# Grouped channel layers on pairs of whole images with 64x64 matmul tiles

### What is the reference?

```python
# x: (64, 64, 112, 112)
def _L0_conv_ref(x, weight, bias, offsets):      # each channel c shifted by offsets[c] = (dh, dw), |dh|, |dw| <= 3
    x_padded = jnp.pad(x, ((0, 0), (0, 0), (P, P), (P, P)))
    sampled = x_padded[:, c_idx[:, None, None], h_idx[:, :, None], w_idx[:, None, :]]
    return jnp.einsum('bchw,co->bohw', sampled, weight) + bias[None, :, None, None]

def _L1_conv_ref(x, weights):                    # w_full: (64, 64), 8 entries a row
    return jnp.einsum('oc,bchw->bohw', w_full, x)

x = x + _L0_conv_ref(_gn(x), L0_conv_weight, L0_conv_bias, L0_conv_offsets)
x = x + _L1_conv_ref(_gn(x), L1_conv_weights)
```

### What was edited?

Two images are worked on side by side: a partition holds the whole plane (12,544 elements) of one channel, channels of one image on partitions 0 to 63 (LOW) and of the other on 64 to 127 (HIGH). A core has 4 pairs instead of 8 images. Every large matmul becomes products of 64x64 tiles. Layer 1 has two for a piece, each from its own half to its own half. Layer 0 has four for a piece: x itself goes through a 64x64 identity into PSUM, two products, and the product with the gathered data is accumulated on it, two more. The gathered data of an image lies on the other half of the partitions, so that these two products go from LOW to HIGH and from HIGH to LOW. They are issued after the following group's identity or layer 1 products, piece by piece. VectorE then reads PSUM alone, subtracts a bias and sums.

Loads, gathers and stores go in seven chunks of 1,792 columns, all alike. There are three pair buffers instead of five image buffers, and one buffer of shifted data, reused chunk by chunk. A chunk of the fourth pair is loaded as soon as the store from its place has landed, and the next store is issued behind that load. The statistics have twin forms for the two halves.

```diff
+PAIRS = IMAGES // 2
+PLANE = H * W
 PIECE = 4 * W
-PIECES = HALF // PIECE
+PIECES = PLANE // PIECE
 GROUP_PIECES = 2
 GROUP = GROUP_PIECES * PIECE
-GROUPS = HALF // GROUP
-CHUNK_GROUPS = ((0, 2), (2, 4), (4, 6), (6, 7))
-CHUNKS = len(CHUNK_GROUPS)
-IMAGE_BUFS = 5
-SHIFT_BUFS = 2
+GROUPS = PLANE // GROUP
+CHUNK_GROUPS = 2
+CHUNK = CHUNK_GROUPS * GROUP
+CHUNK_PIECES = CHUNK // PIECE
+CHUNK_ROWS = CHUNK // W
+CHUNKS = PLANE // CHUNK
+PAIR_BUFS = 3
 SLOTS = 3
-LAYER1_AFTER = [(0,) * GROUPS, (0, 0, 0, 0, 2, 1, 1)] + [(0, 0, 1, 2, 2, 1, 1)] * (IMAGES - 3) \
-    + [(0, 0, 1, 0, 0, 2, 0)]
-STATS_PIECES = [(0, 0, 0, 1, 2, 2, 2), (2, 4, 1, 2, 5, 0, 0)] + [(1, 0, 2, 5, 6, 0, 0)] * (IMAGES - 3) + [(0,) * GROUPS]
-PIECES_BETWEEN = (1, 2)
-LAYER1_BETWEEN = 2
-LAST_STATS_AFTER, LAST_ROOT_AFTER = 2, 3
+LOW, HIGH = slice(0, C), slice(C, P)
+LAYER1_AFTER = [(0,) * 14, (1,) * 11 + (0,) * 3, (0,) * 3 + (1,) * 11, (1,) * 14]
+LAYER1_BETWEEN = 3
...
+STATS_AFTER = [(0, 0, 0, 0, 2, 2, 0, 0, 2, 2, 0, 0, 2, 2), (2, 2, 2, 2, 2, 2, 2, 2, 3, 3, 3, 3, 0, 0),
+               (2, 2, 2, 2, 2, 2, 2, 2, 3, 3, 3, 3, 0, 0), (0,) * 14]
+STATS_BETWEEN = (4, 4)
+GATHER_AFTER = 4
+LAST_STATS_AFTER = 1
...
+        pairs = [sb(f"pairs{b}", [P, PLANE]) for b in range(PAIR_BUFS)]
+        shifted = [sb(f"shifted{j}", [P, CHUNK]) for j in range(CHUNKS)]
...
+            def load(n, j):
+                if n >= PAIR_BUFS:
+                    sp.wait_ge(stored[n % PAIR_BUFS][j], 16 * pair_uses(n - PAIR_BUFS))
+                elif n == PAIR_BUFS - 1 and j == 0:
+                    sp.wait_ge(w1_placed, 1)
+                sp.dma_start(pair(n)[:, chunk_span(j)], x_pairs[n, :, chunk_span(j)]) \
+                    .then_inc(x_loaded[n % PAIR_BUFS][j], 16)
+            def store(n, j):
+                sp.wait_ge(l1_evacuated, n * GROUPS + (j + 1) * CHUNK_GROUPS)
+                sp.dma_start(out_pairs[n, :, chunk_span(j)], pair(n)[:, chunk_span(j)]) \
+                    .then_inc(stored[n % PAIR_BUFS][j], 16)
...
+                    load(n, j)
+            for n in range(PAIR_BUFS, PAIRS):
                 for j in range(CHUNKS):
-                    sp.wait_ge(stored[b][j], 16 * len(range(b, IMAGES, IMAGE_BUFS)))
+                    store(n - PAIR_BUFS, j)
+                    load(n, j)
+            for n in range(PAIRS - PAIR_BUFS, PAIRS):
+                for j in range(CHUNKS):
+                    store(n, j)
...
+            for n in range(PAIRS):
                 pool.wait_ge(index_ready, n + 1)
-                if n > 0:
-                    pool.wait_ge(x_loaded[n % IMAGE_BUFS][0], 16 * image_uses(n))
-                for j, (first, end) in enumerate(CHUNK_GROUPS):
-                    if n >= SHIFT_BUFS:
-                        pool.wait_ge(l0_filled, (n - SHIFT_BUFS) * GROUPS + end)
+                pool.wait_ge(x_loaded[n % PAIR_BUFS][GATHER_AFTER], 16 * pair_uses(n))
+                for j in range(CHUNKS):
+                    if n > 0:
+                        pool.wait_ge(l0_filled, (n - 1) * GROUPS + (j + 1) * CHUNK_GROUPS)
                     nc.gpsimd.indirect_dma_start(
-                        shift_buf(n)[:, chunk_span(j)], None, x_elements,
-                        bass.IndirectOffsetOnAxis(ap=index[:, n, first:first + 1], axis=0)) \
-                        .then_inc(gathered[n % SHIFT_BUFS][j], 16)
+                        shifted[j][:], None, x_elements,
+                        bass.IndirectOffsetOnAxis(ap=index[:, n, j:j + 1], axis=0),
+                        bounds_check=SHARE + 2 * HALO - 1, oob_is_err=False).then_inc(gathered[j], 16)
...
+            then(V.tensor_tensor(gather_shift[:], flat_shift[:], to_other[:], ALU.add))
...
-                V.scalar_tensor_tensor(group(image(n), g), products_in(slot_of(0, t)), bias0[:, n % 2, :],
-                                       group(image(n), g), ALU.add, ALU.add,
-                                       accum_out=x1_sums[:, n % 2, 0, g:g + 1]).then_inc(l0_added, 1)
+                V.tensor_scalar(pieces_of(pair(n), g), products_in(slot_of(0, t)), minus_bias0[:, n % 2, :], None,
+                                ALU.subtract, ALU.add, accum_out=x1_sums[:, n % 2, 0, g:g + 1]).then_inc(l0_added, 1)
...
-            def products(weight, source, g, slot):
-                from_, into = group(source, g), products_in(slot)
-                for k in range(GROUP_PIECES):
-                    ins = nc.tensor.matmul(into[:, k, :], weight, from_[:, k, :], start=True, stop=True)
-                return ins
...
+            def from_shifted(t, k):
+                n, g = divmod(t, GROUPS)
+                if k == 0:
+                    if g % CHUNK_GROUPS == 0:
+                        pe.wait_ge(edges_fixed, n * CHUNKS + g // CHUNK_GROUPS + 1)
+                    pe.wait_ge(x_summed, t + 1)
+                into, weight = products_in(slot_of(0, t))[:, k, :], w0_swapped[:, n % 2, :]
+                piece = shifted_pieces(g)[:, k, :]
+                nc.tensor.matmul(into[HIGH, :], weight[LOW, :], piece[LOW, :], start=False, stop=True)
+                ins = nc.tensor.matmul(into[LOW, :], weight[HIGH, :], piece[HIGH, :], start=False, stop=True)
+                if k == GROUP_PIECES - 1:
+                    ins.then_inc(l0_filled, 1)
...
+                weight = identity[:]
+                for k in range(GROUP_PIECES):
+                    into, piece = products_in(slot_of(0, t))[:, k, :], pieces_of(pair(n), g)[:, k, :]
+                    nc.tensor.matmul(into[LOW, :], weight[LOW, :], piece[LOW, :], start=True, stop=False)
+                    ins = nc.tensor.matmul(into[HIGH, :], weight[HIGH, :], piece[HIGH, :], start=True, stop=False)
+                    if k == GROUP_PIECES - 1:
+                        ins.then_inc(x_summed, 1)
+                    if waiting is not None:
+                        from_shifted(waiting, k)
+                waiting = t
...
+                weight = w1_scaled[:, n % 2, :]
+                for k in range(GROUP_PIECES):
+                    into, piece = products_in(slot_of(1, t))[:, k, :], pieces_of(pair(n), g)[:, k, :]
+                    nc.tensor.matmul(into[LOW, :], weight[LOW, :], piece[LOW, :], start=True, stop=True)
+                    ins = nc.tensor.matmul(into[HIGH, :], weight[HIGH, :], piece[HIGH, :], start=True, stop=True)
+                    if k == GROUP_PIECES - 1:
+                        ins.then_inc(l1_filled, 1)
+                    if waiting is not None:
+                        from_shifted(waiting, k)
+                waiting = None
```

### What does the profiler show before the change?

One profiled execution on the slowest core, in us unless ns is written; L12 is line 12 of the kernel. 1 busy time (PEld: TensorE's weight loads), 2 busy tenths in 40 slices (PEclk: granted clock), 3 DMA queues, 4 the chain that ended last, 5 costly groups with the idle time before them and its releaser, 6 DMA issues.

```text
span 242.3 us, 2019 instructions; the slowest of 8 cores (240.0 to 242.3 us)
## 1 busy us (share of the span) xinstructions
PE 195.3 (81%) x530; PEld 97.9 (40%) x530; DVE 170.9 (71%) x483; ACT 121.3 (50%) x187; POOL 35.6 (15%) x45
## 2 busy tenths in 40 slices
PE   0512993488799999999999993799967999999940
PEld 0512441333444554454455441344423544555510
DVE  4477299859998999899799961959739988723000
ACT  2020155033575776575675660556607765686640
POOL 2930060060033014000320000500023000000000
PEclk9985599689999999999999999689999999999996
DMA  6999999999999999999999999999999999999994
GB/s 100 302 331 333 328 334 342 310 344 304 321 331 331 308 340 367 330 327 289 302 339 308 322 333 290 336 320 319 289 311 314 346 408 344 347 350 352 348 360 178
DMA packets 13611, 77.45 MB, mean 320 GB/s; under 512 B 1696, under 2 KB 1824, under 8 KB 13600
## 3 DMA queue, kind: packets, MB, share of 16 engines
q1 hardware_dynamic: 9504, 51.63, 63.4%
q0 software_dynamic: 4096, 25.69, 34.1%
HBM read 51.63 MB, written 25.69 MB: 319 GB/s over the span
## 4 chain that ended last, share of the span: by engine, by line
PE 44%; DMA 32%; DVE 16%; SPq 2%; ACT 1%; issue 1%; DVEq 0%
PE slot L534 42%; DMA out<-images 19%; DMA images<-in_x 12%; DVE images L459 6%; DVE bn L376 5%; PE mean_ps L578 1%; DVE shifted L451 1%; PE stats_ps L565 1%; ACT images L292 1%; DVE shifted L447 1%; SPq L219 1%; PE stats_ps L571 1%; SPq L226 1%; ACT square_out L282 0%; DVE moments L380 0%
## 5 line engine op out<-in xcount | busy, mean ns | idle before, releaser
L534 PE MATMUL slot<-shifted,w_scaled 128*128 128x448 f32 x224 | 97.1, 567 | 9.4 <-DVE images L459 6.5
L534 PE MATMUL slot<-images,w_scaled 128*128 128x448 f32 x224 | 94.5, 562 | 0.0
L459 DVE SCALAR_TENSOR_TENSOR images<-slot,bias,images 128x896 f32<-128x896 f32 x56 | 64.0, 1143 | 21.6 <-PE slot L534 21.4
L292 ACT ACTIVATE images<-slot,bias 128x896 f32<-128x896 f32 x56 | 56.2, 1006 | 36.3 <-PE slot L534 30.2
L376 DVE BATCH_NORM_STATS2 bn<-images 128x6 f32<-128x448 f32 x112 | 62.3, 612 | 15.0 <-DMA images<-in_x 15.0
L282 ACT ACTIVATE square_out<-images,shift_guess 128x896 f32<-128x896 f32 x56 | 57.9, 1034 | 27.2 <-DVE images L459 27.2
L534 PEld LDWEIGHTS slot<-shifted,w_scaled 128*128 128x128 f32 x224 | 41.7, 196 | 47.2 <-issue 33.5
L534 PEld LDWEIGHTS slot<-images,w_scaled 128*128 128x128 f32 x224 | 43.6, 198 | 39.9 <-issue 39.7
L269 POOL DMA_INDIRECT shifted<-in_x,index x32 | 30.5, 955 | 144.6 <-issue 73.1
L297 ACT ACTIVATE small<-small 128x1 f32<-128x1 f32 x16 | 3.2, 203 | 37.3 <-DVE small L409 19.9
L578 PE MATMUL mean_ps<-x_stats_g,w_scaled 128*128 128x1 f32 x32 | 6.0, 256 | 8.1 <-DVE w_scaled L424 5.1
(11 more groups left out here) (42 smaller groups left out, 58.3 us busy)
## 6 DMA issues: line engine op xcount, KB each, us to landing
images<-in_x SPq DMA_DIRECT2D x24, 896.0 KB, 12.8
out<-images SPq DMA_DIRECT2D x24, 896.0 KB, 14.7
images<-in_x SPq DMA_DIRECT2D x8, 448.0 KB, 15.4
out<-images SPq DMA_DIRECT2D x8, 448.0 KB, 15.8
shifted<-in_x,index POOLq DMA_INDIRECT x32, 13.2
params<-in_parameters SPq DMA_DIRECT2D x1, 239.0 KB, 3.4
offs<-in_offsets SPq DMA_DIRECT2D x1, 1.0 KB, 1.8
```

Source lines behind the costliest of these rows:

```text
L292: nc.scalar.activation(group(image(n), g), products_in(slot_of(1, t)), ACT.Identity, bias=bias1[:, n % 2, :]).then_inc(l1_evacuated, 1)
L459: V.scalar_tensor_tensor(group(image(n), g), products_in(slot_of(0, t)), bias0[:, n % 2, :], group(image(n), g), ALU.add, ALU.add, accum_o ...
L534: ins = nc.tensor.matmul(into[:, k, :], weight, from_[:, k, :], start=True, stop=True)
```

### How fast was the old version?

| | |
|---|---|
| time, median of 3 runs | 251.25 us (249.77 to 252.57) |
| span of the profiled execution, slowest core | 242.3 us |
| spans of the eight cores | 240.0 to 242.3 us |
| mean granted clock of the two dies | 0.927 and 0.938 |
| TensorE busy | 195.3 us (81%) |
| VectorE busy | 170.9 us (71%) |
| ScalarE busy | 121.3 us (50%) |
| bytes moved by DMA, read / written | 51.63 / 25.69 MB |

### Did it help?

The changed kernel takes 291.16 us (median of 4 runs, 288.86 to 294.15), the kernel before 250.8 us beside it. The ratio is 1.156, 95% interval 1.147 to 1.164: 40 us slower. The span of the profiled execution is 292.4 us; its time is 294.15 us, 1.8 us above it. All readings are of the slowest core. Its eight cores ended between 277.6 and 292.4 us; the median core ended at 282 us, beside 242 us before.

What follows compares the result with a forecast made beforehand. DMA was taken to bound the kernel: 242.3 us of span + 4 for round trips - 3 for stores alone + 1 for the tail = 244 to 245, plus 9 us outside the span: 253.5 us, between 244 and 306.

Steps and rivals of the forecast that it cites:

- the tail: At the end of the kernel: a deeper tail adds 1 us to the span.
- the round trips: Fourth pair's seven loads each wait for a store, next store behind; gather fills most holes: 3 to 5 us.
- a slow TensorE: Layer 0 products: only two overlap, 4.56 us a group, 295 us of span, 304 us of time; almost two chances in five.
- the late start: First pair takes 6.4 MB before its statistics, about 20 us; other loads are queued, so DMA doesn't stop.
- VectorE's saving: VectorE no longer reads x; the same bytes move, so this cannot shorten the end by itself.
- stores that run alone at 347 GB/s: Last two stores of a pair, 12.8 MB, run mostly alone at 347 GB/s instead of 320: minus 3 us.
- 2.28 us a group if the four tiles stream together: TensorE, 24 instructions of 64x64 for 896 columns: four quadrants together take 2.28 us, 128 us in all, hidden.
- 9 us between span and time: Outside the span: 9 us are added to 244 to 245 us of span to give the time.

### Why the forecast held in direction and missed the loss

The direction came true by little more than an even chance, and the loss came about otherwise than forecast: a loss of 2 us was put down to the tail and the round trips, and the 306 us at the top of the range stood for a slow TensorE that did not appear. That 291.16 us lie within the range is luck.

The main cause of the 40 us is that the chain of compute (statistics, layer 0, statistics, layer 1) comes late when it works on pairs, and that DMA, which bounded the kernel before, then runs out of work. It idles for 12 us between 90 and 180 us and for 40 us from 210 us on; the kernel before kept it at a share of 0.94 from 200 us to its end. The pair delays the chain at the start, where nothing goes on before two images are loaded and gathered: the first layer 0 add comes at 42 us instead of 27, the second pair at 102 us where the third image came at 75. It delays it at the end, where the last unit is a quarter of the work: 14 groups of layer 0 at 3.0 to 3.3 us, 8 us for a chain of statistics and 25 us for 14 groups of layer 1 and their stores, together 76 us. When it begins, 30 of 56 groups of layer 1 are still to be made and almost no store lies ready; in the kernel before it was 15 of 56, and about half of what was left lay ready.

The start weighs more than the end. The last two images begin 42 us later than before (34 on the median core) and then take 76 us instead of 68, so most of the loss is there when the last pair begins. Three runs bear on it:

- With the loads in time and the second pair's load held back until four of the first pair's seven gathered chunks were in, the first gather no longer shared DMA with loads that nobody needed yet. The chain waited 13.6 us for it instead of 38.0, and the second pair, the last pair and the end all came 8 us earlier than with the loads in time alone.
- With nothing changed in the kernel before but a late first add, so that its third image began at 103 us, it took 15.7 us more. By that some 16 of the 40 us are the late start. This is an estimate, as DMA idled early there and late here.
- With each load issued two stores later the changed kernel took 283.04 us instead of 291.16: the order of loads and stores cost 8 us.

The remaining 16 us or so, if the terms add up, are left to the slower pace (49 us from the second pair to the third, where the kernel before took 45 for two images) and to the last pair. With all repairs together, loads in time, no identity, the held load and earlier statistics for the second pair, DMA was full up to 180 us, the last pair still took 78 us and the kernel was 10% slower than before. What the last pair's size costs is read from the traces and not shown: a pair kernel with smaller first and last units was not tried.

Point by point:

- DMA bounds the kernel, the bytes are the same, and VectorE's saving gives nothing, the forecast said. This held for the stretch up to 90 us, at a share of 0.99 and 329 GB/s. VectorE was 17 us less busy and nothing came of it. Not even the add got shorter, 1,147 ns beside 1,143.
- It put 3 to 5 us on the round trips of stores and loads, whose holes the gather would fill. This is mis-sized, and the first term to fail. DMA idled for 12 us from 90 to 180 us, and the reorder gave 8 us of time. The gather fills little, because its chunks too wait, for layer 0 of the pair before: GpSimd stood idle for 114.9 us before its gathers until TensorE had done that.
- It put 1 us on the deeper tail and took 3 us off for stores that run alone at 347 GB/s. This step failed. The stores of the last two pairs were taken as lying ready in a queue: 12.8 MB at 347 GB/s are 37 us. They are made by layer 1 in the last 76 us, and DMA moved 158 to 191 GB/s between 210 and 270 us. With 40 us of idle DMA there, where the kernel before had 3 from 210 us on, the tail was worth tens of us and not -2; part of that is the late start, which comes out here.
- It took the late start as free, since the first pair's 6.4 MB don't stop DMA. This step failed too, and by the runs it weighs most. DMA did stay full, and still the late start wasn't free: what it delayed came back as idle DMA at the end. Images 2 and 3 began at 102 us instead of 75, and 8 us won there were 8 us at the end.
- It let TensorE decide: 2.28 us a group if the four tiles stream together, 4.56 us if a product's second instruction holds up the next tile's first, which would give 304 us. Neither came. The four tiles start within 0.02 us and a product's second instruction follows some 0.4 us later, so they do overlap, as the Trainium skill says in "TensorEngine Tiling (Array Packing)", Tiling Modes: different tiles can execute in parallel. But the work isn't spread evenly. The identity products, which carry x into PSUM, and those of layer 1 both use the two tiles that go from a half to the same half: 8 instructions of 0.375 us in a row for each group, 3.0 us, which is what the 128x128 kernel also paid (8 of 0.38 us). The identity used up just what tiling had gained. The range reached up to 306 us for the sake of this branch, and the 291 us fell into it by another cause.
- Taking the identity out, with VectorE adding x instead, gained nothing by itself (290.47 us). The three buffers in PSUM (slots) close a loop of the same length: products 1.5 us, VectorE's 1.15 us and the hand-overs, 3.13 us. Without the identity and with half of VectorE's add left out, the step from add to add fell by just the 0.47 us taken, to 2.66 us. The same page of the Trainium skill, under PSUM Bottleneck, warns that the copy out of PSUM may limit once TensorE is faster; the trace agrees, as latency in the loop and not as a busy engine (in the changed kernel VectorE was busy for 14 of the 30 us from 210 us on).
- It put 9 us between span and time. This is wrong: the profiled execution of the changed kernel has 292.4 us of span in 294.15 us of time, and executions of the kernel before beside the experiments had spans of about 2 us under their times. It did no harm to the forecast, as the 9 us stood in the time before as well.

### What carries over to other kernels?

Before enlarging the unit of work, price the first and the last unit by themselves: when the first result can exist, with its load and gather sharing DMA with everything queued beside them, and how long the last unit takes from its first instruction to the end, with only the transfers that are left to fill it. A DMA share of 0.99 up to there says nothing about either, since transfers done early leave none for the end, and stores count as ready only when the engine that makes them is ahead of DMA. To see where a loss arises, compare the same work in both kernels and not unit with unit. With tiled matmuls, sum the work of each tile and not of the array, and then count the loop through the output buffers; here both stood at 3.0 to 3.1 us, so that curing one of them alone showed little.

### What did the hardware show?

- Four float32 64x64 products of 448 columns, two instructions each, run side by side: starts within 0.02 us, the next four 0.37 to 0.42 us later. In the trace the first instructions of all four products start before the second of any.
- Weight loads of 64x64 float32 took 139 to 141 ns on average, those of 128x128 196 to 198 ns.
- The operation on VectorE that reads only PSUM is no faster than the one that reads PSUM and SBUF: 1,147 and 1,143 ns for 896 columns.
